# Graph attention passes: where TensorE reads its tile numbers and spreads receivers' scores

**Trace summary.** One profiled execution on the slowest core, in us unless ns is written; L12 is line 12 of the kernel. 1 busy time (PEld: TensorE's weight loads), 2 busy tenths in 40 slices (PEclk: granted clock), 3 DMA queues, 4 the chain that ended last, 5 costly groups with the idle time before them and its releaser, 6 DMA issues. The chain is left out here.

```text
span 5956.3 us, 90473 instructions
## 1 busy us (share of the span) xinstructions
PE 4291.7 (72%) x22227; PEld 3328.4 (56%) x22228; DVE 3976.5 (67%) x8362; ACT 3118.9 (52%) x8998; POOL 3418.9 (57%) x3592
## 2 busy tenths in 40 slices
PE   4799999999775666666656666666665666666666
PEld 2577777777564555555545555555524555555552
DVE  4688888888653333333467777777775777777777
ACT  3799999999544444444444344343343434333332
POOL 2466666666106777777426666666603666666660
PEclk8899999999888888888777777777787777777777
DMA  7333333333214554554334444444304444444442
GB/s 255 96 94 93 93 93 94 93 93 93 67 36 136 135 136 133 135 135 133 111 101 126 129 130 124 129 129 124 111 6 121 123 122 123 125 121 126 120 110 90
DMA packets 677753, 676.59 MB, mean 114 GB/s; under 512 B 457142, under 2 KB 546135, under 8 KB 675851
## 3 DMA queue, kind: packets, MB, share of 16 engines
q0 software_dynamic: 173552, 491.76, 29.0%
q1 hardware_dynamic: 363791, 153.85, 10.1%
q10 hardware_dynamic: 140316, 29.88, 2.4%
HBM read 616.96 MB, written 57.70 MB: 113 GB/s over the span
## 5 line engine op out<-in xcount | busy, mean ns | idle before, releaser
L1852 POOL DMA_INDIRECT g3rows<-sender_rows,g3idx x880 | 840.1, 955 | 653.4 <-issue 254.8
L869 POOL DMA_INDIRECT g1rows<-rows,g1idx x880 | 831.7, 945 | 548.9 <-DMA g1idx<-src_of 281.2
L1103 POOL DMA_INDIRECT c0rows<-rows,c0idx x880 | 861.3, 979 | 484.4 <-issue 345.0
L1852 POOL DMA_INDIRECT g2rows<-sender_rows,g2idx x880 | 839.9, 954 | 515.0 <-issue 244.8
L1132 ACT ACTIVATE c0z<-c0rows,c0sh 128x128 f32<-128x128 f32 x2640 | 792.2, 388 | 0.0
L990 DVE TENSOR_TENSOR acc<-acc,g1psA 128x258 f32 x660 | 279.8, 424 | 720.7 <-PE g1psA L895 569.5
L898 PE MATMUL g1psA<-g1rows,g1sel 128*128 128x129 f32 x2640 | 472.8, 347 | 358.4 <-DMA g1rows<-rows,g1idx 318.6
L1884 PE MATMUL g3psA<-g3rows,g3sel 128*128 128x136 f32 x2640 | 468.9, 342 | 348.2 <-DVE g3rows L2078 268.5
L1884 PE MATMUL g2psA<-g2rows,g2sel 128*128 128x132 f32 x2640 | 452.4, 335 | 349.6 <-DVE g2rows L2078 266.7
L898 PEld LDWEIGHTS g1psA<-g1rows,g1sel 128*128 128x128 f32 x2640 | 453.5, 258 | 401.5 <-issue 347.1
L1884 PEld LDWEIGHTS g3psA<-g3rows,g3sel 128*128 128x128 f32 x2640 | 430.2, 244 | 401.0 <-issue 293.2
(11 more groups left out here) (439 smaller groups left out, 8938.3 us busy)
## 6 DMA issues: line engine op xcount, KB each, us to landing
g2bc<-dst_rows SPq DMA_DIRECT2D x55, 512.0 KB
g3bc<-dst_rows SPq DMA_DIRECT2D x55, 512.0 KB, 3.7
g1f<-in_edge_attr SPq DMA_DIRECT2D x103, 256.0 KB, 3.4
c0rows<-rows,c0idx POOLq DMA_INDIRECT x880, 2.8
g1rows<-rows,g1idx POOLq DMA_INDIRECT x880
g2rows<-sender_rows,g2idx POOLq DMA_INDIRECT x880
g3rows<-sender_rows,g3idx POOLq DMA_INDIRECT x880
rbf_steps<-prep_extra POOLq DMA_DIRECT2D x7, 1024.0 KB, 8.9
```

What stands on the lines that cost most here:

```text
L869: g.indirect_dma_start(rows[b][:, u, 0:D], None, k.table, bass.IndirectOffsetOnAxis(ap=idx[b][:, u:u + 1], axis=0)).then_inc(r_sem[b], 16)
L1103: g.indirect_dma_start(rows[b][:, m, place(n), :], None, k.table, bass.IndirectOffsetOnAxis(ap=idx[b][:, 4 * m + n:4 * m + n + 1], axis=0) ...
L1852: g.indirect_dma_start(rows[b][:, u, 0:TW], None, k.sender_rows, bass.IndirectOffsetOnAxis(ap=idx[b][:, u:u + 1], axis=0)).then_inc(gas[b] ...
```

**Starting point.**

| | us |
|---|---|
| median of 3 runs | 5967.39 (5966.63 to 5969.93) |
| the profiled execution's own time | 5958.41 |
| its span in the profile | 5956.3 |
| busy: PE / DVE / ACT / POOL | 4291.7 / 3976.5 / 3118.9 / 3418.9 |

**Task.**

```python
logits = leaky_relu(a_src[src] + a_dst[dst] (+ a_edge in layer 2), 0.2)     # (edges, 8 heads)
ex     = exp(logits - segment_max(logits, dst)[dst])
out    = segment_sum(xl[src] * (ex / segment_sum(ex, dst)[dst])[:, :, None], dst, n)
```

**Patch.** TensorE reads the tile numbers for batch t+1 at the beginning of batch t, and spreads batch t+1 behind the turn back of batch t instead of ahead of the factors. The spread raises a semaphore of its own, `sp`, on which VectorE's `score` and `transpose_hot` wait; `dt` counts turns back alone, so every other wait on it is one lower and stands for the same event.

```diff
         @block.tensor
-            def spread(t, b, i):
-                _, at = nc.values_load_multi_w_load_instructions(
+            def tiles_of(t):
+                return nc.values_load_multi_w_load_instructions(
                     k.node_of[0:1, ds(t * K, U)], engines=[PE], min_val=0, max_val=NT - 1,
...
+            def spread(t, at):
                 pe.wait_ge(S["oh"], t + 1)
                 reach(pe, S["z"], t)
                 for u in range(U):
                     ins = nc.tensor.matmul(psE[:, u * 3 * H:(u + 1) * 3 * H], oneT[:, u * P:(u + 1) * P],
                                            wide(k.recv[:, ds(at[u], 1), :]), start=True, stop=True)
-                return ins
+                ins.then_inc(S["sp"], 1)
...
             def body(t, b, i):
...
+                if not last_one:
+                    at = tiles_of(t + 1)
                 if not first:
                     sums(t - 1, before, 0)
                 turn(t)
...
                     sums(t - 1, before, 3)
-                if not (isinstance(t, int) and t == NB - 1):
-                    spread(t + 1, (b + 1) % 3, i + (b + 1) // 3)
                 factors(t, b, i)
                 back(t)
+                if not last_one:
+                    spread(t + 1, at)
 
-            spread(0, 0, 0).then_inc(S["dt"], 1)
+            spread(0, tiles_of(0))
...
             def transpose_hot(t, b, i):
-                reach(v, S["dt"], t)
+                reach(v, S["sp"], t)
...
             def score(t, b, i):
-                v.wait_ge(S["dt"], t + 1)
+                v.wait_ge(S["sp"], t + 1)
```

More of the change, by code:

```diff
@@ L1759, in gat @@
              "init", "oh", "z", "zt", "loc", "tb", "tr", "lev", "arg", "cc", "cp", "cs", "al", "rs", "d", "dt", "w",
-             "msg", "sel", "acc", "c", "v", "mx", "go"]
+             "msg", "sel", "acc", "c", "v", "mx", "go", "sp"]
     es, s = scope(nc, [tag + n for n in names], [(tag + f"ga{b}", k.gathered.pop()) for b in range(3)])
@@ L1808, in gat @@
         ix, lns, hds, aes, gas = ([S[n + str(b)] for b in range(3)] for n in ("ix", "ln", "hd", "ae", "ga"))
-        quarter = [(S["zt"], 2), (S["tb"], 2), (S["cc"], 2), (S["dt"], 3)]
+        quarter = [S["zt"], S["tb"], S["cc"], S["dt"]]
         turned, others, ends_, starts = slice(0, P), slice(P, 2 * P), slice(2 * P, 3 * P), slice(0, P)
@@ L1816, in summed @@
         def summed(eng, t, q):
-            sem, more = quarter[q]
-            reach(eng, sem, t + more)
+            reach(eng, quarter[q], t + 2)
         @block.sync
@@ L1837, in load @@
                 if later(i):
-                    sp.wait_ge(S["dt"], t - 1)
+                    sp.wait_ge(S["dt"], t - 2)
                 sp.dma_start(hd[b][:, :], k.heads[ds(t, 1), :]).then_inc(hds[b], 16)
@@ L1849, in gather @@
                     if u in behind:
-                        reach(g, behind[u], t)
+                        reach(g, behind[u], t if u else t - 1)
                         g.sem_inc(S["go"], 1)
@@ L1859, in _ @@
         def _(pe):
-            def spread(t, b, i):
-                _, at = nc.values_load_multi_w_load_instructions(
+            def tiles_of(t):
+                return nc.values_load_multi_w_load_instructions(
                     k.node_of[0:1, ds(t * K, U)], engines=[PE], min_val=0, max_val=NT - 1,
-                    skip_runtime_bounds_check_because="made in prepare() from counts of at most NT - 1")
+                    skip_runtime_bounds_check_because="made in prepare() from counts of at most NT - 1")[1]
+            def spread(t, at):
                 pe.wait_ge(S["oh"], t + 1)
@@ L1923, in body @@
                 first = isinstance(t, int) and t == 0
+                last_one = isinstance(t, int) and t == NB - 1
+                if not last_one:
+                    at = tiles_of(t + 1)
                 if not first:
@@ L1934, in body @@
                     sums(t - 1, before, 3)
-                if not (isinstance(t, int) and t == NB - 1):
-                    spread(t + 1, (b + 1) % 3, i + (b + 1) // 3)
                 factors(t, b, i)
                 back(t)
+                if not last_one:
+                    spread(t + 1, at)
             pe.wait_ge(S["init"], 6)
-            spread(0, 0, 0).then_inc(S["dt"], 1)
+            spread(0, tiles_of(0))
             triples(pe, NB, body)
             for q in range(4):
-                sums(NB - 1, (NB - 1) % 3, q).then_inc(quarter[q][0], 1)
+                sums(NB - 1, (NB - 1) % 3, q).then_inc(quarter[q], 1)
         @block.scalar
@@ L1973, in body @@
                 a.wait_ge(S["arg"], t + 1)
-                reach(a, S["dt"], t + 1)
+                reach(a, S["dt"], t)
                 nc.scalar.activation(al[:, :], arg[:, :], ACT.Exp).then_inc(S["al"], 1)
@@ L1978, in body @@
                 nc.scalar.activation(cin[:, :], psT[0:HU, brought], ACT.Copy).then_inc(S["cs"], 1)
-                a.wait_ge(S["dt"], t + 2)
+                a.wait_ge(S["dt"], t + 1)
                 by = rows[b][:, :, 0:TW].rearrange("p u (h c) -> p h u c", c=HW)[:, :, :, CH]
@@ L2060, in differ @@
                 v.wait_ge(S["cs"], t + 1)
-                reach(v, S["dt"], t + 1)
+                reach(v, S["dt"], t)
                 nc.vector.scalar_tensor_tensor(out=m1[:, :], in0=ln[b][:, pref], scalar=cin[:, 0:1], in1=loc[:, :],
```

**After the run.**

| | before | after |
|---|---|---|
| median, us | 5967.01 (5959.74 to 5969.93, 4 runs) | 5688.8 (5682.39 to 5691.5, 4 runs) |
| span of the profiled execution, us | 5956.3 | 5689.0 |
| mean granted TensorE clock | 0.826 | 0.854 |
| busy: PE / DVE / ACT / POOL, us | 4291.7 / 3976.5 / 3118.9 / 3418.9 | 4139.0 / 3992.3 / 3121.0 / 3417.0 |

What follows compares the result with a forecast made beforehand. It took a loop through VectorE, TensorE and ScalarE to bound each attention batch, then GpSimd's gathers at 20.4 us; 2.0 and 2.6 us saved in 55 batches each, 110 + 145 = 255 us, gave about 5710 us, range 5660 to 5785.

Steps and rivals of the forecast that it cites:

- the loop was the limit, not an engine: Attention batch: bound by a loop through VectorE, TensorE and ScalarE; VectorE stands idle 5.31 us near its end for TensorE.
- GpSimd's gathers would then be the limit: Attention batch after the change: GpSimd's waits for TensorE vanish; its 16 gathers need 19.7 to 20 us and set the batch.
- The size of the limit: GpSimd's gathers: 955 ns and about 0.28 us of issue each; with an occasional longer issue some 20.4 us a batch.
- The sum: Batches of 22.4 and 23.0 us fall to 20.4 us, saving 2.0 and 2.6 us in 55 batches each.
- the 255 forecast: Predicted saving over both attention passes: 110 + 145 = 255 us.
- What stays of VectorE's wait: VectorE's wait for the turn back, some 4.4 us a batch: about 1 us, factors and turn back, stays.
- The way to the other side: Spread and reading ahead of the first sums cost 4.35 us plus half a microsecond of waiting: 6022 us; slower: chance 0.03.

**Why the prediction was right.**

The forecast was 5710 us, from 5660 to 5785; the kernel took 5688.8 us against 5967.01.

**The main cause.** TensorE read 16 tile numbers between the last sums of one batch and the turn back of the next, on which VectorE stood waiting. That reading took 3.80 us in three batches of four, 2.2 to 2.3 us of it with TensorE idle. The change takes both out of the loop, and VectorE's wait for the turn back fell from 4.4 us a batch to under 0.4. Either repair does it alone: moving only the reading gave 5684.35 us, moving the reading and the spread together behind the turn back 5693.84 us.

**That the loop was the limit, not an engine**, was right: with two of 16 gathers a batch left out, the old kernel's time did not move (5967.96 us against 5965.25), so GpSimd didn't set it; and no other engine was busy for more than 296 of 400 us of the first pass (VectorE, 3400 to 3800 us).

**That GpSimd's gathers would then be the limit** was right, and decided the size. The same two gathers left out of the changed kernel gave 170 us (5518.85), and VectorE waits 1.5 to 1.7 us a batch for gathered rows. Without that limit the change is worth 5968 - 5519 = 449 us; with it 278.

**The size of the limit** was a little too large. The sum had 20.4 us a batch, 20.0 and an allowance for a now and then longer issue; measured were 20.1 to 20.2. Those longer idle times ("issue", ahead of a gather, put down to no other engine) were no property of GpSimd: in the second pass the longest before was 1.5 us (4650 to 5650 us), and after, when nothing holds the gathers up, none of 695 in 900 us is longer than 0.3. The columns are us in total, times and longest; the first line is before, the second after:

```profile
POOL g3rows L1852 <- issue: 201.5, 628, 1.5
...
POOL g3rows L1852 <- issue: 211.7, 695, 0.3
```

The measured batches, 20.16 and 20.13 us, are 0.24 and 0.27 us shorter than the sum's: 28 us in 54 batches of each pass, which covers the 23 us between the 255 forecast and the 278 measured.

**What stays of VectorE's wait** was put at about 1 us, and the loop without gathers at 19 to 19.7 us; with two gathers a batch left out they are 0.35 us, and 18.4 in the first pass and 18.7 in the second. Part of the difference is the clock. In the old kernel TensorE is idle through the rest of the reading, and the factors and the turn back behind it run at a lower granted clock. Stretches of the old kernel, first a batch whose reading took the short time of 1.11 us, then the idle time and what follows it in a batch with the long one; behind the bounds stand the length, TensorE's busy time, those of the other engines, and third from the end the granted clock:

```profile
3975.00:3984.00 9.00, 7.79 (x59) 6.25 (x57) 6.83 (x20) 1.20 (x6) 5.89 (x7) 1.00 0.47 123
...
4002.00:4004.20 2.20, 0.00 (x0) 0.00 (x0) 0.51 (x2) 0.00 (x0) 1.59 (x3) 1.00 0.36 106
4004.20:4008.00 3.80, 3.45 (x21) 2.70 (x21) 0.15 (x1) 0.28 (x2) 2.89 (x4) 0.65 0.40 107
```

A stretch of the new one, in the second pass, from the score work to the turn back and the spread:

```profile
5313.20:5321.00 7.80, 6.50 (x57) 5.46 (x55) 6.05 (x19) 1.63 (x9) 5.97 (x7) 0.98 0.50 146
```

0.65 lies between the two levels, 1.2 and 2.4 GHz; 0.98 is the upper one almost throughout. The first pair of factor matmuls took 0.59 us in the old kernel behind that idle time, 0.38 in its batch with the short reading, where TensorE had not been idle, and 0.38 in the new one.

**The way to the other side**, that reading and spread, put behind the turn back, would hold up the next sums, did not come: there is room for them.
```profile
L1861 PEldq TENSOR_LOAD <-node_of x1: 3800/3800/3800, 5321.0 to 5321.0; - x1
...
L1869 PEldq FUSED_REGOPS  x16: 46/46/46, 5318.9 to 5320.8; - x16
...
L1869 PE MATMUL g3psE<-recv,g3oneT x16: 173/173/183, 5320.4 to 5320.9; 128*128 x16
```

The reading ends at 5324.8 us, and the sums begin at 5325.53 because VectorE's rows are ready then: 0.7 us to spare.

**What the prediction did not see** is that the spread would be three times faster. It moved 2.12 us out of the loop as a block; in fact most of it was a consequence of the late reading. For the time this made no difference, because the spread is hidden either way, but it is why the second half of the change, the spread's new place, turned out to be nearly free of effect: 36 us without the gathers' limit, nothing with it. With that limit lifted, the early reading alone was worth 413 of the 449 us, and reading and spread moved late together 448.

**What to carry to other kernels.**

Read the values that make an engine's addresses well ahead of their use: a late read costs its own time and also the time in which the engine's sequencer would have worked out the addresses ahead of the matmuls. Before pricing work that leaves a loop, find the next limit from the row of the engine that waits for the loop (here 16 gathers of 1.25 us): it decides how much of the gain is kept, and which of several repairs is enough. When two halves of a change each give all of it, look for such a limit, and lift it in an experiment to see what each is worth.

**What the runs showed of the hardware.**

Reading 16 numbers into TensorE's registers took 1.11 us in one batch of four and 3.80 us in the others. In the kernel before, these are a batch with the short time and the next, with the long one:

```profile
L1861 PEldq TENSOR_LOAD <-node_of x1: 1109/1109/1109, 3979.8 to 3979.8; - x1
...
L1861 PEldq TENSOR_LOAD <-node_of x1: 3801/3801/3801, 4000.1 to 4000.1; - x1
```

In both passes the short ones are those for batches 0, 4, 8 and so on to 52 (1.30 us for the very first). VectorE reads 17 numbers from the same table, and it took 1.35 us for these batches and 3.83 for the others, so this isn't a matter of TensorE alone. A batch's numbers lie 17 values, 68 bytes, behind those of the batch ahead, so every fourth begins at a multiple of 16 bytes from the table's start. That this is why is argued, not shown: no run changed the distance. In the batch with the short time the reading ended while the sums still ran, and TensorE wasn't idle ahead of the spread; this is why only three batches of four paid in idle time. The spread was slow there too, 1.82 us, for its address operations began only behind the reading.

The reading of these batches began about 0.2 us after the first matmul of the last quarter of sums (3979.62 and 3979.8 us; 3999.89 and 4000.1), while the quarter's matmuls ran for nearly 2 us more. The Trainium skill, "Perfetto Trace Analysis", section "Sequencer Loop", says that a sequencer pushes an engine's instructions into a queue, where they wait, and starts control instructions itself. By that, it can be ahead of its engine, and the trace agrees: with the reading early, the address operations began 1.6 us ahead of the first matmul that used them. It wasn't ahead without bound: the reading stood behind 14 matmuls of the quarter, which waited for VectorE, and in both batches it began only when they had begun.
